# Short first product for half-empty work items, put first in their expert

**Profile.** How to read it: one execution, slowest core, us unless ns; L and a number is a source line. 1 busy time by engine, 2 the same in 40 slices (tenths; PEclk the granted TensorE clock), 3 DMA queues, 4 the chain that set the end, 5 groups by cost and what they waited for, 6 DMA issues and landing times.

```text
span 422.7 us, 12730 instructions
## 1 busy us (share of the span) xinstructions
PE 390.1 (92%) x4348; PEld 362.8 (86%) x4349; DVE 298.4 (71%) x827; ACT 236.2 (56%) x500; POOL 171.0 (40%) x198
## 2 busy tenths in 40 slices
PE   3899999989999986999999999999999999999990
PEld 3688888878878865889999999999999999999990
DVE  6468787787887884587667756979595956966550
ACT  3487755655666534547448545757373745744440
POOL 4254111111111114026546556757555455664452
PEclk9999999999999996899999999999999999999996
DMA  7981111111111012148932931727354232121330
GB/s 206 376 298 51 39 39 51 43 50 53 37 37 29 26 29 76 33 146 248 300 52 38 247 52 28 235 43 237 44 170 114 38 55 38 30 51 29 50 50 4
DMA packets 33030, 39.90 MB, mean 94 GB/s; under 512 B 6684, under 2 KB 29160, under 8 KB 32872
## 3 DMA queue, kind: packets, MB, share of 16 engines
q1 hardware_dynamic: 23904, 29.04, 20.9%
q0 software_dynamic: 8448, 10.16, 13.8%
q10 hardware_dynamic: 648, 0.31, 0.3%
HBM read 31.03 MB, written 10.03 MB: 97 GB/s over the span
## 4 chain that ended last, share of the span: by engine, by line
PE 65%; issue 11%; DVE 11%; DMA 5%; POOL 2%; ACT 2%; POOLq 1%; ACTq 0%; DVEq 0%
PE ps L643 8%; PE ps L644 8%; PE ps L648 8%; PE ps L658 7%; PE ps L662 7%; PE ps L661 7%; DMA rows<-token_table,get_idx 4%; DVE negmax L969 4%; PE ps L628 2%; PE ps L683 2%; PE ps L454 2%; PE ps L487 2%; PE ps L478 2%; PE ps L460 2%; PE ps L493 2%
## 5 line engine op out<-in xcount | busy, mean ns | idle before, releaser
L879 ACT ACTIVATE h_chunk<-ps,bias_now 128x256 f32<-128x256 f32 x160 | 75.7, 474 | 97.8 <-PE ps L648 89.2
L1504 POOL DMA_INDIRECT out<-yw,put_idx x44 | 75.4, 1713 | 29.6 <-issue 21.6
L643 PE MATMUL ps<-xT_hi,w_hi 128*128 128x256 f32 x320 | 82.9, 281 | 1.9 <-issue 1.9
L644 PE MATMUL ps<-xT_hi,w_lo 128*128 128x256 f32 x320 | 82.2, 279 | 0.0
L658 PE MATMUL ps<-w_hi,hT_lo 128*128 128x256 f32 x280 | 80.0, 286 | 0.0
L661 PE MATMUL ps<-w_lo,hT_hi 128*128 128x256 f32 x280 | 78.2, 279 | 0.0
L662 PE MATMUL ps<-w_hi,hT_hi 128*128 128x256 f32 x280 | 78.1, 279 | 0.0
L648 PE MATMUL ps<-xT_lo,w_hi 128*128 128x256 f32 x320 | 63.4, 279 | 0.0
L643 PEld LDWEIGHTS ps<-xT_hi,w_hi 128*128 128x128 f32 x320 | 60.0, 188 | 2.7 <-issue 2.6
L644 PEld LDWEIGHTS ps<-xT_hi,w_lo 128*128 128x128 f32 x320 | 60.1, 188 | 0.0
L1381 DVE TENSOR_TENSOR hT_lo<-h_chunk,hT_hi 128x512 fp32r<-128x512 f32 x80 | 55.4, 693 | 2.8
(11 more groups left out here) (189 smaller groups left out, 678.2 us busy)
## 6 DMA issues: line engine op xcount, KB each, us to landing
w_raw<-in_L_ffn_W SPq DMA_DIRECT2D x18, 1024.0 KB, 6.6
ctxT<-in_ctx SPq DMA_DIRECT2D x16, 128.0 KB, 2.2
out<-x SPq DMA_DIRECT2D x16, 128.0 KB, 1.7
token_table<-xn SPq DMA_DIRECT2D x16, 128.0 KB, 1.7
x_all<-in_x SPq DMA_DIRECT2D x1, 1536.0 KB, 10.0
b_bc<-in_L_ffn_b SPq DMA_DIRECT2D x1, 1024.0 KB, 14.7
out<-yw,put_idx POOLq DMA_INDIRECT x44, 3.9
rows<-token_table,get_idx POOLq DMA_INDIRECT x40
```

Of the source, the lines that this page charges most:

```text
L643: pe.matmul(hidden, w_hi[:, c, :], xT_hi[:, c, :], start=(c == 0), stop=False)
L644: pe.matmul(hidden, w_lo[:, c, :], xT_hi[:, c, :], start=False, stop=False)
L879: act.activation(h_chunk[:, f % 4, :], ps[:, HB[f % 4], 0:ITEM], ACT.Gelu_apprx_tanh, bias=bias_now[par][:, f:f + 1]).then_inc(h_act, 1)
L1504: pool.indirect_dma_start(out_rows, bass.IndirectOffsetOnAxis(put_idx[:, half:half + 1], 0), yw[half][:], None, bounds_check=N - 1, oob_is ...
```

**Old kernel.**

- median of 3 runs: 422.34 us (421.7 to 427.25)
- profiled execution, its own time: 424.4 us
- its span in the trace: 422.7 us
- busy in the span: TensorE matmul / VectorE / ScalarE / GpSimd: 92% / 71% / 56% / 40%
- mean granted TensorE clock: 0.979
- chain that ended last, by engine: PE 65%, issue 11%, DVE 11%, DMA 5%
- gathers of rows (DMA into rows) on that chain: 4%

**Computes.**

```python
x = x + xattn(layernorm(x), ctx, ctx)            # 16 heads of 16
x = x + ffn(layernorm(x))

def ffn(x):
    gate = softmax(x @ Wg + bg)
    score, idx = top_k(gate, 2)
    score = score / (sum(score) + 1e-08)
    for e in range(8):
        h = gelu(x @ W1[e] + b1[e])              # 256 -> 1024
        y = h @ W2[e] + b2[e]                    # 1024 -> 256
        output += y * combine_weight[..., e:e+1]
```

**Change tried.**

- An item with an empty second half becomes the first of its expert's items instead of the last, in the lists that GpSimd walks through and in TensorE's plan.
- For such an item TensorE takes another branch: the first product is a plain float32 product of 128 columns from the raw weights (16 matmuls instead of 48 of 256 columns). ScalarE copies each item's first half to `x_half` for it, whichever branch is taken.
- The next expert's weights are split during the last item of an expert, not the first (the item before the lists are ready, of expert 1, still splits expert 2's).
- The load of w1 of a later expert waits until the first item of an expert has begun its last half of the second product, since the raw weights are now read by that item; before, it waited for the split alone.

The core of the diff (left out: new semaphores and small tiles, PLAN = 64, and the constants `plan_base`, zero but -PLAN for expert 1 and the rest of expert 0):

```diff
@@ -206,6 +209,7 @@
         TOT = RK + U * NE
         CNT = TOT + NE
         HB = [B_NM, B_O, B_X2, B_Q]
+        x_half = xnT
         x_raw = oT_sb[:].rearrange("p g n -> p (g n)").rearrange("p (c n) -> p c n", c=DC)
         h_raw = pT[:].rearrange("p g j n -> p (g j n)").rearrange("p (f n) -> p f n", f=FC)
 
...
@@ -381,19 +386,19 @@
             sp.wait_ge(xn2_out, NB * 16)
             sp.wait_ge(cw_out, (NU + 1) * 16)
             sp.wait_ge(gat, 96)
-            with sp.Fori(0, NE // 2 - 2) as pair:
-                for i in range(2):
-                    sp.wait_ge(lo1_done, pair * 2 + (i + 1))
-                    load_w1(pair * 2 + (i + 3), 1 - i)
-                    sp.wait_ge(lo2_done, pair * 2 + (i + 1))
-                    load_w2(pair * 2 + (i + 3), 1 - i)
-            for i in range(2):
-                sp.wait_ge(lo1_done, NE - 3 + i)
-                load_w1((NE - 1 + i) % NE, 1 - i)
-                sp.wait_ge(lo2_done, NE - 3 + i)
-                load_w2((NE - 1 + i) % NE, 1 - i)
+            sp.wait_ge(lo2_done, 1)
+            load_w2(3, 1)
             sp.wait_ge(lists, 1)
             done = sp.alloc_register("sp_items_done")
+            sp.reg_mov(done, 3)
+            for phase in range(1, NE - 1):
+                wait_alone(sp, y1_ps, sp.snap(done))
+                load_w1((phase + 2) % NE, phase % 2)
+                if phase < NE - 2:
+                    sp.wait_ge(lo2_done, phase + 1)
+                    load_w2((phase + 3) % NE, (phase + 1) % 2)
+                n = sp.value_load(left_items[0:1, phase:phase + 1], min_val=1, max_val=N // ITEM)
+                sp.reg_add(done, done, n)
             sp.reg_mov(done, 0)
             for e in range(NE):
                 n = sp.value_load(items[0:1, e:e + 1], min_val=2, max_val=N // ITEM)
...
@@ -648,6 +653,18 @@
                         m = pe.matmul(hidden, w_hi[:, c, :], xT_lo[:, c, :], start=False, stop=(c == DC - 1))
                     m.then_inc(h_ps, 1)
 
+            def first_product_of_half(par, k, hc, loads):
+
+                wait_alone(pe, w1_in[par], loads)
+                pe.wait_ge(half_s, k - 2)
+                for f in range(FC):
+                    if f >= 4:
+                        pe.wait_ge(h_act, hc + f - 3)
+                    for c in range(DC):
+                        m = pe.matmul(ps[:, HB[f % 4], 0:P], w1_raw[par][:, c, f * P:(f + 1) * P], x_half[:, c, :],
+                                      start=(c == 0), stop=(c == DC - 1))
+                    m.then_inc(h_ps, 1)
+
             def second_product(par, half, hp):
 
                 y = ps[:, PT + half, 0:D]
...
@@ -695,19 +712,30 @@
                         if f == FC - 1:
                             m.then_inc(signal, 1)
 
-            def item(phase, par, may_be_half=True):
+            def item(phase, par, loads=None):
 
                 k = pe.snap(g)
                 hp = pe.snap(pairs)
-                first_product(par, k, pe.snap(chunks))
-                turn_item(k + 1)
-                pe.wait_ge(lo2_done, phase)
-                pe.wait_ge(y_s, k + 1)
-                if may_be_half:
+                hc = pe.snap(chunks)
+
+                def ahead_of_second():
+                    turn_item(k + 1)
+                    wait_alone(pe, lo2_done, phase)
+                    pe.wait_ge(y_s, k + 1)
+
+                def whole():
+                    wait_alone(pe, lo1_done, phase)
+                    first_product(par, k, hc)
+                    ahead_of_second()
+                    second_product(par, 1, hp)
+                if loads is not None:
                     with pe.If_ne(second_half, 0):
-                        second_product(par, 1, hp)
+                        whole()
+                    with pe.Else():
+                        first_product_of_half(par, k, hc, loads)
+                        ahead_of_second()
                 else:
-                    second_product(par, 1, hp)
+                    whole()
                 second_product(par, 0, hp).then_inc(y_ps, 1)
                 pe.reg_add(g, g, 1)
                 pe.reg_add(chunks, chunks, FC)
...
@@ -716,18 +744,17 @@
             pe.wait_ge(o_sb, NB)
             turn_item(1)
             first_item()
-            pe.wait_ge(lo1_done, 1)
-            item(1, 1, may_be_half=False)
+            item(1, 1)
             pe.wait_ge(lists, 1)
             with pe.Fori(0, NE // 2) as pair:
                 for i in range(2):
                     phase = bass.ds(pair * 2 + (i + 1), 1)
-                    plan = pe.value_load(pe_plan[0:1, phase], min_val=0, max_val=N // ITEM * 2)
-                    wait_alone(pe, lo1_done, pair * 2 + (i + 1))
-                    pe.reg_mov(second_half, plan)
-                    with pe.Fori(0, plan // 2 + 1) as _i:
-                        item(pair * 2 + (i + 1), 1 - i)
-                        pe.reg_add(second_half, second_half, -2)
+                    plan = pe.value_load(pe_plan[0:1, phase], min_val=0, max_val=N // ITEM * PLAN)
+                    others = pe.snap(plan // PLAN)
+                    pe.reg_mov(second_half, plan - others * PLAN)
+                    with pe.Fori(0, others + 1) as _i:
+                        item(pair * 2 + (i + 1), 1 - i, (pair + (i + 1)) * 16)
+                        pe.reg_add(second_half, second_half, -1)
 
 
         @block.scalar
...
@@ -880,7 +907,9 @@
                                    bias=bias_now[par][:, f:f + 1]).then_inc(h_act, 1)
 
                 act.wait_ge(xt_ps, k + 1)
-                act.copy(xT_hi[:], ps[:, OB, :].rearrange("p (c n) -> p c n", c=DC)).then_inc(xt_hi, 1)
+                item_v = ps[:, OB, :].rearrange("p (c n) -> p c n", c=DC)
+                act.copy(x_half[:], item_v[:, :, 0:P]).then_inc(half_s, 1)
+                act.copy(xT_hi[:], item_v).then_inc(xt_hi, 1)
                 if loads is not None:
                     round_quarters(1 - par, range(2), loads)
 
...
@@ -899,9 +928,9 @@
             def expert(e, pair, par):
                 n = act.value_load(more_items[0:1, bass.ds(e, 1)], min_val=1, max_val=N // ITEM - 1)
                 act.wait_ge(bias_s, e + 1)
-                gelu_item(e, par, (pair + par + 1) * 16)
                 with act.Fori(0, n) as _i:
                     gelu_item(e, par)
+                gelu_item(e, par, (pair + par + 1) * 16)
 
             p = act.alloc_register("act_pairs")
             act.reg_mov(p, 0)
...
@@ -1332,11 +1363,11 @@
             did(dve.tensor_scalar(items[:], cnt_i[:, 1], 2.0, None, ALU.max))
             did(dve.tensor_scalar(more_items[:], cnt_i[:, 1], 2.0, -1.0, ALU.max, ALU.add))
             settle()
+            did(dve.scalar_tensor_tensor(pe_plan[:], more_items[:], float(PLAN), plan_base[:], ALU.mult, ALU.add))
             did(dve.scalar_tensor_tensor(last_full[:], items[:], 2.0, tiles_of[:], ALU.mult, ALU.is_equal))
             did(dve.tensor_tensor(left_items[:], items[:], taken[:], ALU.subtract))
-            did(dve.tensor_tensor(pe_plan[:], more_items[:], taken[:], ALU.subtract))
             settle()
-            dve.scalar_tensor_tensor(pe_plan[:], pe_plan[:], 2.0, last_full[:], ALU.mult, ALU.add).then_inc(plan_s, 1)
+            dve.scalar_tensor_tensor(pe_plan[:], last_full[:], float(PLAN // 2), pe_plan[:], ALU.mult, ALU.add).then_inc(plan_s, 1)
 
             route_add(NU)
             dve.wait_ge(ids_s, NU + 1)
...
@@ -1403,9 +1434,9 @@
 
                 n = dve.value_load(more_items[0:1, bass.ds(e, 1)], min_val=1, max_val=N // ITEM - 1)
                 take_bias(e + 1, 1 - par)
-                item(e, 1 - par)
                 with dve.Fori(0, n) as _i:
                     item(e)
+                item(e, 1 - par)
 
             dve.wait_ge(lists, 1)
             take_bias(2, 0)
...
@@ -1556,25 +1587,34 @@
                 wait_alone(pool, idx_s, k - 2)
                 get_rows(get_idx)
 
-            def item(e, i):
+            def item(column):
 
                 k = pool.snap(g)
-                col = e * TPE + i * 2
+                col = pool.snap(column)
                 next_rows(k, col)
                 put_rows(k)
                 pool.reg_mov(col_of_next, col)
                 pool.reg_add(g, g, 1)
 
-            with pool.Fori(0, m) as i:
-                item(1, i + 1)
+            col_of_item = pool.alloc_register("pool_column_of_item")
+            col_of_rest = pool.alloc_register("pool_column_of_rest")
+
+            def other_items(e, m):
+
+                pool.reg_mov(col_of_item, e * TPE + m * 2)
+                pool.reg_mov(col_of_rest, e * TPE + 2)
+                with pool.Fori(0, m):
+                    item(col_of_item)
+                    pool.reg_mov(col_of_item, col_of_rest)
+                    pool.reg_add(col_of_rest, col_of_rest, 2)
+
+            other_items(1, m)
             with pool.Fori(2, NE) as e:
                 m = pool.value_load(more_items[0:1, bass.ds(e, 1)], min_val=1, max_val=N // ITEM - 1)
-                item(e, 0)
```

(15 more changed lines are left out.)

**Effect.** Run time went down by 1.3%.

The changed kernel takes 419.62 us (median of 20 runs) where the kernel before takes 423.6 us beside it; the ratio is 0.9872, 95% interval 0.9843 to 0.9901, about 5.4 us less. The ratio compares the fast runs of the two kernels alone, and the medians of all runs lie 4.0 us apart.

A forecast was written before the change was run, and what follows sets the result against it. TensorE was taken to set the pace in the expert stage, its matmuls almost without idle time. 422.3 - 8.3 - 1.5 + 2.5 + 2 + 1.5 = 418.5 us, stated as 418, 8 times in 10 between 411 and 424.

The forecast's parts named there:

- the savings: TensorE, expert stage: 8.3 us from the shorter first product and 1.5 us from issue gaps, 9.8 us gained.
- the 6 us to be given back: Expert stage losses: 2.5 us waiting for VectorE's splits, 2 us for the branch, 1.5 us for gathered rows.
- the 2 us for the branch: TensorE, start of every item: another branch and register waits cost 0.1 us each, 2 us over 20 items.
- 4.1 us for 16 plain float32 matmuls of 128 columns: First product of five half-empty items: 4.1 us instead of 5.76, saving 1.65 us each, 8.3 us.
- The issue gaps behind half-empty items: TensorE, 0.63 us gap behind a half item ending its expert: about 0.3 us less inside an expert, 1.5 us saved.
- the pace of its splits of hidden chunks: VectorE, half-empty items: 4.6 us of splits in about 7 us, 0.5 us of waiting each, 2.5 us lost.
- the strongest way to the other side: Expert stage: w1 load hits gathers, branch shows; 14 us lost against 9.8 gained, near 427 us; no separate chance given.
- the next gather has less cover behind it: Row gathers, expert stage: the next starts only after the item's own split, so TensorE waits cost 1.5 us.

**Why the prediction was right, and which terms were not.**

The prediction was 418 us, 411 to 424; the kernel took 419.62 us, 0.9872 of the one before. The mechanism was right, a shorter first product in five items, partly given back. That the number came out so near is in part luck: the savings were put at 9.8 us and measured 11.6, and of the 6 us to be given back the 2 us for the branch did not show, while the 3.4 us lost to weight loads were not in the sum. The main cause of the outcome: the short product takes 10 us off TensorE, and more than a third of that is lost because the weight loads now run beside the puts and gathers of short items. With the loads cut to 1/32 of their bytes the changed kernel took 410.5 us instead of 419.62, and the kernel before, cut in the same way, 421.99 us instead of the 424.33 us of the whole one beside it.

- **The saving was larger than forecast.** The prediction took 4.1 us for 16 plain float32 matmuls of 128 columns against 5.76 us, 8.3 us in five items, between 4.4 us by the key projection's 0.28 us each and 3.8 us by 0.12 us a record (two records a matmul). Back to back they take 3.67 us, 0.23 us each, against 5.65 us: 2.0 us in each item, 10 us. The projection's figure came from runs of four matmuls; the lower bound, 0.12 us a record, was the better one. The issue gaps behind half-empty items, forecast to give 1.5 us, fell from 1.9 us ahead of the first product to 0.3 us.
- **The branch costs next to nothing.** 2 us were set aside for the second branch and its register waits in 20 items. Whole items that wait for no transfer take 11.53 to 11.86 us from one first product to the next in the kernel before (mean 11.75), and 11.61 to 11.86 us in the changed one (mean 11.79).
- **VectorE does hold up the item, for another reason.** The prediction allowed 2.5 us for the pace of its splits of hidden chunks. In the short item without a load, a half of the second product takes 3.15 us instead of 2.83, and the kernel before already took 3.07 to 3.08 us there, so the short product adds 0.1 us. Of the others, three took 3.05 to 3.25 us, and the first 4.18 us, behind a wait of 1.6 us for a put. The larger loss was not in the sum: VectorE waits for the put of the item before, then starts the next item's splits late, and TensorE runs at VectorE's pace in the whole item behind. In the changed kernel these waits are 21.4 us (5.5 before), and 6.2 us once the loads are cut.
- **The loads were named in the strongest way to the other side, with the wrong victim.** That rival let the load of w1 run into the gather of the next rows and lose 1 us at each of eight expert changes. TensorE's waits for gathered rows in the stage rose only from 2.0 to 2.5 us, 1.3 of them in one place; it was mainly the put that the loads delayed. Where no load runs, the scaling that needs the put starts 2.35 us after its issue has ended, and behind the four half-empty items that have loads beside them 5.0 to 6.5 us after. Their stretches, half-empty item and the whole one behind it, took 19.77 to 23.58 us; the fifth, without a load, took 19.01 us.
- **The account, from one trace each.** From the first matmul of the split items to the last matmul, the change is worth 226.1 - 222.5 = 3.6 us with the loads, and 222.9 - 215.9 = 7.0 us without them. Of the 10 us, so, 3.4 us go to the loads, which cost the changed kernel 6.6 us and the kernel before 3.2. The other 3 us, and some 1.5 us won from issue gaps, are lost to the short item itself. The prediction set aside 1.5 us because the next gather has less cover behind it: without loads TensorE waits 2.0 us for gathered rows in the changed kernel and not at all in the one before. How the rest divides was not settled.
- **The times agree where the granted clock was alike.** In the executions with a mean granted clock of 0.99 or more, the kernel before, measured beside the later runs, took 422.17 us on average (5 executions), the changed one 416.79 (5), the changed one with small loads 410.34 (4) and the one before with small loads 418.77 (2). So the change is worth 5.4 us with the loads and 8.4 without, and the loads cost the changed kernel 6.5 us and the one before 3.4. The 11.5 us between the medians of the two runs with small loads (410.5 and 421.99) are too large for the change: most executions of the first had the higher clock, most of the second the lower. Some 1 us of the gain lies behind the last matmul, where a whole item now comes last.
- **Much of the loads' cost comes from where they start, and not from the short item, as far as one trace each shows.** With small loads the five stretches of a half-empty item and the whole one behind it were 6.1 us shorter together, 3.7 of them in the first, where w1 and w2 start 0.42 us apart. With the short product alone undone that stretch was still the longest, 24.82 us against 20.71 to 21.36 in the other four, with a put waited for 5.6 us.
- **Releasing the loads later did not show a gain.** Released one item later, with nothing left out, they let the puts through (7.7 us of waits) but delayed gathers (2.5 to 4.6 us of TensorE's waits), and the time was 0.9869 of the kernel before (0.9799 to 0.9938), which four executions cannot tell from 0.9872. With the short product undone alone, the rest of the change gave 0.9968 (0.9922 to 1.0014), so most of the gain is the short product's.

The Trainium skill, page "DMA: Bandwidth & Descriptors", section "Issuing engines are not separate DMA queues", says that transfers started by the scalar, sync or gpsimd engine run on the same 16 DMA engines and interleave. The trace agrees: behind the end of a put's issue on GpSimd, the scaling that needs it starts 5.43 us later beside loads started by SyncE, 2.35 us later without one, and 2.33 us later beside loads of 1/32 of the bytes.

**What to carry to other kernels.**

When a step of a pipeline gets shorter, look at the buffer that is emptied by a transfer at its end: the round trip of that transfer, not the engine's work, can set the pace of the next step. Before releasing a large load at a new place, see which small transfers are in flight there; cut its bytes under the same semaphores to learn what it costs, since at another time it may only choose another victim. Price a short matmul sequence from a dense run, not from an isolated group of four.

**What was not expected of the hardware.**

The time ahead of the expert stage differs from run to run with TensorE's granted clock. The stretches 160 to 170 and 170 to 180 us of the kernel before, and then of the kernel before with small loads (us; busy of PE, PEld, DVE, ACT, POOL; granted clock; DMA share; GB/s):

```profile
160.00:170.00 10.00, 7.64 (x55) 5.96 (x56) 3.64 (x15) 4.15 (x8) 5.13 (x8) 0.63 0.30 94
170.00:180.00 10.00, 10.00 (x54) 8.65 (x53) 5.93 (x37) 4.94 (x10) 0.00 (x0) 0.86 0.17 32
```

```profile
160.00:170.00 10.00, 6.15 (x64) 4.98 (x63) 5.00 (x20) 5.87 (x12) 5.12 (x8) 1.00 0.27 84
170.00:180.00 10.00, 9.19 (x59) 7.66 (x59) 8.14 (x50) 7.02 (x13) 0.41 (x1) 1.00 0.11 28
```

In the first the clock is granted in part at its lower level (a mean of 0.63 and 0.86, between 1.2 and 2.4 GHz); in the second it stays at 2.4 GHz. What TensorE did just ahead does not tell the two apart: in the 10 us before, it was busy 7.38 us in the first and 7.99 us in the second, but 7.98 us in the changed kernel with small loads, which was granted 0.87 and 0.78 in these stretches. So the cut loads are not the reason either, and the cause stays open. The first split item starts at 186.42 us in the first and at 183.88 us in the second, though TensorE's work ahead of it is the same. The difference of 2.5 us between these two starts says nothing about the expert stage; the stage's own start and end do, or the times of executions with a like granted clock.
